# Group convolutions and routing of a graph network in one block instead of two, with batches reordered and routing eight turns behind

## The diff under test

Both blocks become one of 28 turns. Turn t does the convolution stages of batches t, t-1 and t-2 as before, and the routing stages of graphs block i = t - 8, so turns 0 to 7 hold convolution alone, 8 to 17 hold both, 18 to 27 routing alone. The batches are put into an order in which the rows of the first graphs are complete early. The scaling of the inputs (`xs`) goes from VectorE to ScalarE. PSUM banks are shared: the transposed `ys` go into `p_y`, the last product into `p_z`, degree sums and logits into one bank. The routing loops are unrolled.

```diff
+            RG = 2 * R
+            NB = B // RG
+            order = [(0, 0), (1, 0), (2, 0), (3, 0), (4, 0), (0, 1), (0, 2), (1, 1), (0, 3), (2, 1), (0, 4), (3, 1),
+                     (4, 1), (0, 5), (1, 2), (0, 6)]
+            item = [sum(GB[:g]) + b for g, b in order]
+            LAG = 8
-            p_deg = bank(ctx, "p_deg", [P, 512])
             p_y = bank(ctx, "p_y", [P, R, D])
-            p_t = bank(ctx, "p_t", [P, R, D])
+            p_z = bank(ctx, "p_z", [P, R, D])
...
+            def phases(t):
+                i = t - LAG
+                return (t < NGB, 1 <= t <= NGB, 2 <= t <= NGB + 1,
+                        0 <= i < NB, 1 <= i <= NB, 2 <= i <= NB + 1, 3 <= i <= NB + 2, 4 <= i <= NB + 3)
+            TURNS = range(NB + 4 + LAG)
...
 # GpSimd
+                    for t in TURNS:
+                        b = t - LAG - 1
+                        if 0 <= b - 1 < NB:
+                            degrees(b - 1)
+                        if t < NGB:
+                            group_roots(t)
+                        if t + 1 < NGB:
+                            add(t + 1)
+                        if 0 <= b < NB:
+                            roots(b)
...
 # ScalarE
+                        if third:
+                            for k in range(RG):
+                                ins = nc.scalar.activation(xl[b % 2][:, k, :], xtok[:, RG * b + k, :], ACT.Identity,
+                                                           scale=groot[b % 2][:, k:k + 1],
+                                                           bias=gnb[b % 2][:, k:k + 1])
                         if middle:
+                            nc.scalar.activation(yt[:, :], p_y[:, :, :].rearrange("p r d -> p (r d)"), ACT.Copy)
+                        if first:
+                            act.wait_ge(xsb_ready, t + 1)
+                            for k in range(R):
+                                last = nc.scalar.activation(xs[p][:, k, :], xg[p][:, k, :], ACT.Identity,
+                                                            scale=dsc[p][:, k:k + 1], bias=xsb[p][:, k:k + 1])
...
 # TensorE, in the order of a turn: degree sums, p_y, p_z, then
+                        if logits:
+                            pe.wait_ge(xt_ready, 2 * i - 4)
+                            pe.wait_ge(lg_ready, i - 2)
+                            for k in range(RG):
+                                last = nc.tensor.matmul(p_lg[:, k * E0:(k + 1) * E0],
+                                                        xt[:, k // R, (k % R) * P:(k % R + 1) * P], wgt[:, :],
+                                                        start=True, stop=True)
                         if middle:
                             for k in range(R):
-                                last = nc.tensor.transpose(p_t[:, k, :], ys[:, k, :], ident)
+                                last = nc.tensor.transpose(p_y[:, k, :], ys[:, k, :], ident)
+                        if sel_:
+                            nc.tensor.matmul(p_sel[:, :, :].rearrange("p r d -> p (r d)"), sel[:, :],
+                                             ct[i % 2][:, :, :].rearrange("p r d -> p (r d)"),
+                                             start=True, stop=True).then_inc(sel_done, 1)
                         if back:
                             for k in range(R):
-                                last = nc.tensor.matmul(p_o[:, k, :], ag[(j - 2) % GA][:, k, :], zs[:, k, :],
+                                last = nc.tensor.matmul(p_z[:, k, :], ag[(t - 2) % GA][:, k, :], zs[:, k, :],
                                                         start=True, stop=True)
+                        if third:
+                            turn_rows(i - 2, 0)
 # p_h, then turn_rows(i - 2, 1)
...
 # VectorE
-                        if first:
-                            for k in range(R):
-                                last = nc.vector.tensor_scalar(xs[p][:, k, :], xg[p][:, k, :], mv[p][:, k, 0:1],
-                                                               dsc[p][:, k:k + 1], ALU.subtract, ALU.mult)
+                            nc.vector.scalar_tensor_tensor(xsb[p][:, :], mv[p][:, :, 0], -1.0, dsc[p][:, :],
+                                                           ALU.mult, ALU.mult).then_inc(xsb_ready, 1)
 # the search steps and the routing statistics stand between the convolution's steps of the same turn
```

More of the change, by code:

```diff
@@ L198, in build @@
         an_loaded = pair("r_an_loaded")
+        w_loaded = sem("w_loaded")
         with ExitStack() as ctx:
+            RG = 2 * R
[3 more added lines that the diff above has]
+            item = [sum(GB[:g]) + b for g, b in order]
+            need = [max(min(t for t, (g, b) in enumerate(order)
+                            if g == h and (b + 1) * R * GPT[g] >= min(B, RG * (i + 1)))
+                        for h in range(len(GROUPS))) for i in range(NB)]
+            LAG = 8
             xg = [alloc(ctx, f"xg{p}", [P, R, D]) for p in range(2)]
@@ L217, in build @@
             dsc = [alloc(ctx, f"dsc{p}", [P, R]) for p in range(2)]
+            xsb = [alloc(ctx, f"xsb{p}", [P, R]) for p in range(2)]
             wdi = [alloc(ctx, f"wdi{p}", [P, R]) for p in range(2)]
@@ L226, in build @@
             orl = [alloc(ctx, f"orl{p}", [P, R, D]) for p in range(2)]
-            p_deg = bank(ctx, "p_deg", [P, 512])
+            ct = [alloc(ctx, f"ct{p}", [2 * GR, R, D]) for p in range(2)]
+            lt = alloc(ctx, "lt", [P, RG, E0])
+            wd = alloc(ctx, "wd", [P, RG, E0])
+            tv = [alloc(ctx, f"tv{k}", [P, RG]) for k in range(3)]
+            gst = alloc(ctx, "gst", [P, RG, 6])
+            gmv = [alloc(ctx, f"gmv{p}", [P, RG, 2]) for p in range(2)]
+            gpre = [alloc(ctx, f"gpre{p}", [P, RG]) for p in range(2)]
+            groot = [alloc(ctx, f"groot{p}", [P, RG]) for p in range(2)]
+            gnb = [alloc(ctx, f"gnb{p}", [P, RG]) for p in range(2)]
+            xl = [alloc(ctx, f"xl{p}", [P, RG, D]) for p in range(2)]
+            xt = alloc(ctx, "gxt", [P, 2, W])
             p_y = bank(ctx, "p_y", [P, R, D])
-            p_t = bank(ctx, "p_t", [P, R, D])
+            p_z = bank(ctx, "p_z", [P, R, D])
             p_h = [bank(ctx, f"p_h{c}", [P, W]) for c in range(2)]
-            p_z = bank(ctx, "p_z", [P, R, D])
-            p_o = bank(ctx, "p_o", [P, R, D])
+            p_sel = bank(ctx, "p_sel", [2 * 32, R, D])
+            p_gt = [bank(ctx, f"p_gt{h}", [P, R, D]) for h in range(2)]
+            p_thin = bank(ctx, "p_thin", [P, 512])
+            p_deg = p_thin[:, 0:R]
+            p_lg = p_thin[:, 64:64 + RG * E0]
             c_loaded = sem("g_consts_loaded")
@@ L261, in build @@
             orl_ready = sem("g_orl_ready")
-            stored = pair("g_stored")
-            batch_of = [(g, b) for g in range(len(GROUPS)) for b in range(GB[g])]
+            rows_stored = pair("g_stored")
+            ct_loaded = pair("r_loaded")
+            deg_ready = sem("r_deg_ready")
+            sel_done = sem("r_sel_done")
+            x1_ready = sem("r_x1_ready")
+            gstat_s = sem("r_stat_s")
+            gmv_s = sem("r_mv_s")
+            gpre_ready = sem("r_pre_ready")
+            groot_done = sem("r_root_done")
+            gnb_ready = sem("r_nb_ready")
+            xl_ready = sem("r_xl_ready")
+            gt_done = sem("r_t_done")
+            xt_ready = sem("r_xt_ready")
+            lg_done = sem("r_lg_done")
+            lg_ready = sem("r_lg_ready")
+            tk = sem("r_top_steps")
+            TK = 12
+            xln_stored = pair("r_stored")
+            def phases(t):
[3 more added lines that the diff above has]
+            TURNS = range(NB + 4 + LAG)
             with nc.Block() as block:
@@ L270, in load @@
                     def load(j):
-                        sp.dma_start(xg[j % 2][:, :, :], x_grp[j]).then_inc(loaded[j % 2], 16)
-                        sp.dma_start(ar[j % 2][:, :, :], a_grp[j]).then_inc(loaded[j % 2], 16)
+                        sp.dma_start(xg[j % 2][:, :, :], x_grp[item[j]]).then_inc(loaded[j % 2], 16)
+                        sp.dma_start(ar[j % 2][:, :, :], a_grp[item[j]]).then_inc(loaded[j % 2], 16)
                     def store(j):
-                        g, b = batch_of[j]
+                        g, b = order[j]
                         rows = GPT[g] * GN[g]
@@ L278, in store, with load_rows, load_adjacency, store_normalised @@
                         sp.wait_ge(orl_ready, j + 1)
-                        sp.dma_start(dst, orl[j % 2][0:rows, :, :]).then_inc(stored[j % 2], 16)
+                        sp.dma_start(dst, orl[j % 2][0:rows, :, :]).then_inc(rows_stored[j % 2], 16)
+                    def load_rows(i):
+                        t = need[i]
+                        for p in range(2):
+                            sp.wait_ge(rows_stored[p], 16 * ((t + 2 - p) // 2) + 1)
+                        if i >= 2:
+                            sp.wait_ge(sel_done, i - 1)
+                        for g in range(len(GROUPS)):
```

(183 more changed lines are left out.)

346 lines of the change are left out of this document (88 added, 258 removed).

## What the kernel has to compute

```python
def _graph_conv(x, adj, W, b):
    A = adj + jnp.eye(n, dtype=adj.dtype)
    deg = jnp.sum(A, axis=-1)
    deg_safe = jnp.where(deg == 0, 1.0, deg)
    dinv = jnp.where(deg == 0, 0.0, deg_safe ** (-0.5))
    norm_adj = dinv[:, :, None] * A * dinv[:, None, :]
    support = jnp.einsum('bnd,de->bne', x, W)
    return jax.nn.relu(jnp.einsum('bnm,bme->bne', norm_adj, support) + b)

# x: (128, 128, 128); x_n = layernorm(x)
for g, idx in enumerate(GROUPS):                # 5 groups of 25, 9, 7, 6, 6 nodes
    h = _graph_conv(x_n[:, idx, :], adj[:, idx][:, :, idx], W1[g], b1[g])     # 128 -> 256
    out_g = _graph_conv(h, adj[:, idx][:, :, idx], W2[g], b2[g])              # 256 -> 128
    fused = fused.at[:, idx, :].add(softmax(fusion_w)[g] * out_g)
x = x + fused
gate_scores = layernorm(x) @ Wg.T + bg          # 8 experts
topk_scores, topk_idx = top_k(gate_scores, 2)
...
```

## Where the time went without the edit

| what | before |
|---|---|
| measured time, median of 3 | 1374.83 us |
| profiled execution: time, span | 1372.08 us, 1370.1 us |
| busy over the span: PE, DVE, ACT, POOL | 89%, 84%, 71%, 62% |
| mean granted TensorE clock | 0.915 |
| last instruction of the first block's pipeline (ACT, L358) starts at | 138.95 us |
| first selection matmul of the second block starts at | 145.94 us |

### Profiler output for the unedited kernel

The page is one execution under the profiler, slowest core; times in us unless marked ns, Lnnn a source line. Parts: engine busy times, 40 slices in busy tenths (PEclk is TensorE's granted clock), DMA queues, the critical chain, the costliest instruction groups (busy, mean ns, idle before and its releaser), DMA issues. The chain is left out here.

```text
span 1370.1 us, 22628 instructions
## 1 busy us (share of the span) xinstructions
PE 1222.8 (89%) x6288; PEld 884.6 (65%) x6288; DVE 1150.0 (84%) x4081; ACT 974.2 (71%) x1883; POOL 843.3 (62%) x781
## 2 busy tenths in 40 slices
PE   5999699736599999999999997189999999999998
PEld 4787356625477777777777775166666666666665
DVE  5886588899689989999999997578898899898885
ACT  1333356558389999999999996177787777777784
POOL 3432355477577777777777772776666666666630
PEclk9999555567699999999999999589999999999999
DMA  5666365440122233232222244122222232222210
GB/s 171 220 216 198 95 182 168 125 165 1 28 79 78 78 81 76 79 80 77 77 80 82 79 73 73 52 64 72 70 75 73 70 76 72 70 76 72 70 47 24
DMA packets 137636, 124.82 MB, mean 91 GB/s; under 512 B 15630, under 2 KB 117106, under 8 KB 136371
## 3 DMA queue, kind: packets, MB, share of 16 engines
q1 hardware_dynamic: 119219, 88.06, 20.5%
q0 software_dynamic: 18304, 35.44, 12.1%
HBM read 83.78 MB, written 39.67 MB: 90 GB/s over the span
## 5 line engine op out<-in xcount | busy, mean ns | idle before, releaser
L1077 POOL DMA_INDIRECT exg<-xln_scratch,eidx x284 | 318.9, 1123 | 126.1 <-issue 69.4
L1370 POOL DMA_INDIRECT yg<-expert_rows_scratch,idx x256 | 253.9, 992 | 95.0 <-issue 72.4
L1216 DVE TENSOR_TENSOR ehl<-ehr,ehh 128x512 fp32r<-128x512 f32 x284 | 194.7, 685 | 28.0 <-ACT ehh L1101 27.9
L1098 ACT ACTIVATE ehr<-p_eh,bc 128x512 f32<-128x512 f32 x284 | 195.9, 690 | 26.4 <-PE p_eh L1136 17.9
L1101 ACT ACTIVATE ehh<-ehr 128x512 fp32r<-128x512 f32 x284 | 179.6, 632 | 9.0
L1134 PE MATMUL p_ey<-ehh,wh 128*128 128x512 f32 x284 | 125.1, 441 | 1.6 <-DVE ehl L1216 1.6
L1377 POOL TENSOR_TENSOR root_l<-pre_l,mhalf 128x4 f32<-128x4 f32 x64 | 66.6, 1040 | 96.1 <-DVE pre_l L1657 95.4
L1134 PE MATMUL p_eh<-exh,wh 128*128 128x512 f32 x284 | 124.2, 437 | 1.5 <-DVE exl L1211 1.5
L1136 PE MATMUL p_eh<-exh,wl 128*128 128x512 f32 x284 | 112.7, 397 | 0.0
L1135 PE MATMUL p_eh<-exl,wh 128*128 128x512 f32 x284 | 112.1, 395 | 0.0
L1136 PE MATMUL p_ey<-ehh,wl 128*128 128x512 f32 x284 | 112.0, 394 | 0.0
(11 more groups left out here) (227 smaller groups left out, 3187.3 us busy)
## 6 DMA issues: line engine op xcount, KB each, us to landing
expert_rows_scratch<-eyo SPq DMA_DIRECT2D x71, 256.0 KB
xtok<-in_x_tok SPq DMA_DIRECT2D x8, 1024.0 KB, 5.4
an<-in_a_t SPq DMA_DIRECT2D x16, 512.0 KB, 4.5
xln_scratch<-xl SPq DMA_DIRECT2D x16, 512.0 KB, 5.2
at<-in_a_t SPq DMA_DIRECT2D x32, 256.0 KB, 3.0
out<-outx SPq DMA_DIRECT2D x32, 256.0 KB, 2.6
wj<-in_w_grp SPq DMA_DIRECT2D x16, 321.0 KB, 3.1
exg<-xln_scratch,eidx POOLq DMA_INDIRECT x284
```

The lines of the kernel that those rows point to most:

```text
L1077: pool.indirect_dma_start(out=xg[p][:, k, :], out_offset=None, in_=xln_d, in_offset=bass.IndirectOffsetOnAxis(ap=idx[p][:, k:k + 1], axis=0))\
L1098: nc.scalar.activation(hr[c % 2][:, :], p_h[c][:, :], ACT.Relu, bias=bc[p][:, c:c + 1])\
L1216: nc.vector.tensor_tensor(hl[:, c, :], hr[c % 2][:, :], hh[:, c, :].bitcast(F32), ALU.subtract)\
L1370: pool.indirect_dma_start(out=yg[p][:, c, k, :], out_offset=None, in_=y_d, in_offset=bass.IndirectOffsetOnAxis(ap=idx[p][:, c, k:k + 1], a ...
```

## Expected

It took mixed turns to be bound by TensorE and VectorE, both nearly full: 72 + 112 + 64 = 248 us against 275, a gain of 27 us, part given back for waits, so 1351 us, range 1330 to 1388.

## Timing with the edit

Change in run time: -2.9%.

The changed kernel takes 1335.12 us (median of 4 runs, 1331.7 to 1336.78) against 1374.89 us: ratio 0.971, 95% interval 0.9695 to 0.9726, a gain of 40 us. The profiled execution has a span of 1334.8 us (1370.1 before), busy shares of 89% (PE), 85% (DVE), 75% (ACT), 63% (POOL) and a mean granted clock of 0.937 (0.915 before).

What follows compares the result with a forecast made beforehand.

Steps and rivals of the forecast that it cites:

- The prediction's first step: Separate routing before the change: TensorE busy 25.2 of 27 us at clock 0.56, about half that load being the low clock.
- The sum: Start of the kernel to the end of routing: 72 + 112 + 64 = 248 us against 275, a gain of 27 us.
- ten mixed turns: Turns holding convolution and routing: 12.5 us for a full one, 9 to 11 for thin ones, 112 us for ten.
- the end part: Last ten routing turns, alone: 66 us before, to stay or shrink a little; 64 us in the sum.
- the 3 us held back for waits in the longer program order: Whole kernel: part of the 27 us gain given back for waits in the longer program order, giving 1351 us.
- The convolution term: Start of the kernel: eight turns of convolution alone, with the start, take 72 us.
- The strongest way to the other side: Mixed turns: TensorE stays at half clock, about 19 us a turn, 175 for ten, kernel near 1410 us; chance of slower 0.18.

## Afterwards

### Why the prediction was right, and which term was off

- **The main cause.** The kernel became 40 us faster (1374.9 to 1335.1 us) because ten of the twenty routing turns run inside convolution turns. With the routing put behind the whole convolution again, and every other edit kept, it took 1373.6 us, 1.000 times the kernel before (0.9983 to 1.0017). The new batch order, the joined block, the unrolled turns and the scaling on ScalarE bring nothing in sum: with them the routing began 5.7 us later, behind a longer convolution, and was 5.6 us shorter.

- **What a shared turn saves.** Before, a convolution turn took 7.23 us and a routing turn about 7.3 us, 14.5 us together; the five mixed turns that hold all of TensorE's work for both average 11.1 us, and three of them take 10.43 us. In those three TensorE's records have no gap, and the granted clock is 1.00. The routing's share of TensorE is 1.07 us of selection, 1.85 us of logits and two transposes of 0.60 us each, 4.1 us by the records; apart, at the half clock, the same took about 7.5 us (1.97, 3.58 and some 2). Two extra matmuls that hold TensorE 1.29 us lengthened such a turn by 1.29 us, so TensorE sets it. In the other two (11.42 and 12.69 us) TensorE waited for VectorE, which is busy 11.15 and 11.79 us in them; with the input scaling given back to VectorE the five turns took 58.0 us instead of 55.4. So a shared turn is close to the limit of both engines.

- **The prediction's first step, that low clock and a full TensorE bound the separate routing, was half the story.** It read TensorE's 25.2 busy of 27 us at a clock of 0.56 as the limit. TensorE was full there, but other limits stood close behind it. With extra wide matmuls in the separate routing the clock stood at 0.87 to 0.99, and a turn still took 7.3 us; ScalarE waited 24.8 us in 11 turns for the store of an earlier buffer, as it had before (27.1 us in 12). In the mixed turns ScalarE has no such wait. Nor is the store the whole of it: in the kernel with the routing put behind the convolution that wait is gone too, and a turn took 6.9 us on average at a clock of 0.62, with VectorE busy 5.9 us of it. From that an estimate of the clock's own worth is at most 15 us of the 38.5 that sharing brings; the rest would be that the two stages' engines and chains fill each other's waits. No run held the separate routing at the full clock without extra work, so this split is an estimate. The sum did not rest on this step, since it left the separate turns at their old length.

- **The terms of the sum.** It put the convolution with the start at 72 us, ten mixed turns at 112 us and the end part at 64 us, 248 us in all. They measured 72.4, 104.5 and 64.6 us, 241.5 us. The term that was mis-sized is the mixed turn: 12.5 us were allowed for a full one, on the ground that two nearly full engines bound to each other turn by turn must lose time. The loads were about right (VectorE was put at 10.5 us and was busy 9.75 to 11.79 in turns 12 to 15; TensorE was put at 10.6 and needs 10.43), and so was the reason: time was lost in turns 13 and 14. But it was lost in two turns of five, so turns 11 to 15 averaged 11.1 us and not 12.5. Turn 10, still without logits, lost the most (13.0 us).

- **The rest of the difference.** The routing before ended at 277.4 us, not 275, which adds 2.4 us to the gain, and the 3 us held back for waits in the longer program order were not needed. Together with the mixed turns that makes 35.9 us in the profiled executions; the medians differ by 40 us, and where the other 4 lie is not shown. So the gain came out at 40 us against a forecast of 24, with the time inside the range, near its lower end.

- **The convolution term was right by two errors, which is luck.** Turn 8 began at 68.5 us before, not 72; the change made turns of convolution alone longer, 8.14 us against 7.23, and so gave back 3.9 us. In them GpSimd's add, let go a turn earlier, runs into VectorE's small product `dinv`, which takes 1.15 us instead of 0.16. In one run a turn of the same program in which the add happened to come behind `dinv` took 7.23 us, and the next one, with the collision, 8.14. With the add put back behind the scaling, `dinv` was 0.16 us again but the turn still 7.85 us, since TensorE then waits for the add, and the time did not change (1334.2 us).

- **The strongest way to the other side did not happen.** Half clock in the mixed turns would have meant about 19 us a turn; the granted clock there was 0.87 in turns 10 and 14 and 1.00 in the others from 8 to 17. The Trainium skill, page "TensorE: Matmul & The Clock Gate", section "What's actually happening", says that the clock is throttled by default and that activity releases it. The trace agrees only in part: the mixed turns without a gap ran at 1.00 and the logits there took 1.85 us, but the routing apart took 3.58 us for them at half clock, though TensorE's records had hardly a gap there either.

### What to carry to other kernels

Two stages in a row that each fill TensorE's records may still be worth sharing a turn, if one of them fills it with slow records: sum both stages' TensorE time at the full clock and VectorE's time as it is, and take the larger as the least that the shared turn can last. Here that was some 10.5 us, and the turns took 11.1 us on average. Before the cause of a slow stage is put on the clock, look at what the other engines wait for in it; here ScalarE still waited for a store to free its buffer, and the turn stayed at 7.3 us, when the clock rose. When an edit seems to change nothing, compare the stages: the scaling moved between engines lengthened some turns and shortened others by as much. An add that is let go earlier for one engine can fall on another's critical step, so read the lengths of the small instructions again after a reorder.

### What the runs showed of the hardware

A stretch in which TensorE's records have no gap can stand at the half clock throughout. In the kernel before, the separate routing (thin logits, transposes and a selection) was busy for 23.74 of 23.74 us at a granted clock of 0.50:

```profile
158.48:182.22 23.74, 23.74 (x81) 15.97 (x80) 17.87 (x92) 13.74 (x31) 14.43 (x8) 0.50 0.65 184
```

With three extra 128x384 matmuls a turn it was busy less, 23.3 of 27 us, at 0.99. Which property of the extra matmuls the clock answers to, no run shows.

VectorE's product of two 128x4 operands took 1.15 us, instead of 0.16, when it came 0.14 us behind the start of GpSimd's 1.26 us add, and ended with it. The Trainium skill, page "SBUF — State Buffer", section "Who interferes with whom", says that a VectorE instruction with two inputs in SBUF contends with a GpSimd instruction that reads SBUF, and that the order of issue decides which of them blocks. The trace agrees: 51.26 plus 1.15 us is 52.41, and the add ends at 52.38.
